# Attention by units of eight heads: two score banks and two transpose banks in place of three and one

## The chip, the cores and the metric

The kernel runs on one core of one Trainium2 chip. The core has a matrix engine, TensorE (PE in the rows; PEld is its weight load), and four others: VectorE (DVE), ScalarE (ACT), GpSimd (POOL) and SyncE (SP), which here only issues loads and stores. Each engine works through its own list of instructions in order, and semaphores tie the lists together. TensorE writes into eight PSUM banks of 128 x 512 fp32 values. The metric is the device time of one execution, in microseconds; less is better.

## What is computed

Eight layers follow each other on x (16 batches of 128 tokens, 256 wide): self-attention, cross-attention to a context of 128 tokens, a feed-forward layer; one cross-attention with 8 heads of 256 and a norm after it; then cross-attention, self-attention, cross-attention and feed-forward. Five of the eight are attention with 16 heads of 64:

```python
h = layernorm(x, g, b)
q = (h @ Wq).reshape(b, n, 16, 64)      # k, v from h or from the context
sim = jnp.einsum('bihd,bjhd->bhij', q, k) * scale
attn = jax.nn.softmax(sim, axis=-1)
out = jnp.einsum('bhij,bjhd->bihd', attn, v).reshape(b, n, 1024)
x = out @ Wo + bo + x
```

## The kernel before

**Tiling.** A layer is a phase. A phase runs over eight groups of two batches (256 tokens); `groups` writes group 0 out, loops over groups 1 to 5, and writes groups 6 and 7 out. Weights and activations of the dense products are split into a rounded and a low part, so that each product is three matmuls (`three`, L1235 to L1237); scores, transposes and the weighting of V are plain fp32.

**One group of attention.** Its 16 heads and two batches make eight quads: quad i holds four heads of batch i % 2. For each quad, TensorE computes scores (`scores`, L1317, two matmuls into a bank of psS), VectorE the row maxima (L931), ScalarE the four exponentials (L600), VectorE the reciprocals of their sums (L939), GpSimd the product with them (L500), TensorE four transposes into psT (L1272), VectorE the copy to PT (L944), and TensorE the weighting of V (`weigh`, L1342, four matmuls of 64 columns into psO). ScalarE (`round_o`, L607) and VectorE (`low_o`, L948) then split the result, and `merge` multiplies it with Wo (L1235 to L1237, psO<-WBh,Oh).

**What lies between.** While group g attends, TensorE computes q, k and v of the group after it in twelve pieces, k = 0 to 11: `project` for q (even k) and keys (odd k), `values` for the last four. They go to the two banks psG in turn; piece k waits (`free`) until piece k - 2 has been drained. Drains: q by `drain_q` on ScalarE, keys by `drain_k` on both (L970 on VectorE for keys 0 and 2), values by `drain_v` on both. K is kept as a tile that is zero-filled once, with the two heads of a pair in rows of their own. VectorE also works out the layer norm of the group two ahead, in 16 small parts (`norm_part`), two after each quad; part 0 is two BN_STATS, the last writes Z.

**The tail of a group** (`tail_order`): for a group whose next but one is of a cross-attention X0, M0, X1, C0, M1, C1; otherwise X0, M0, X1, M1. X is a transpose of normalised tokens (L1247), C one of the context (L1255), M the merge of one batch. Their psG uses go on counting from 12, and M counts as well: the VectorE addition of the residual (L955) frees it. The scores of the next group's quad 0 stand after X1.

**Banks.** psS has three, psT one, psO two, psG two. Quad i uses psS[i % 3] and PT[i % 2]. The feed-forward layers and the 8-head layer use the same banks.

**Groups.** There are 40 groups of attention: 38 compute the projections of a following attention group, two (the last ones before each feed-forward layer) do not. 22 of the 38 have the tail with C0 and C1, 16 the tail without.

## Time and profile before

| | |
|---|---|
| median of 3 runs | 2291.77 us (2288.55 to 2293.06) |
| span of the profiled execution | 2290.4 us |
| PE busy | 2214.4 us, 97% |
| PEld busy | 1937.6 us, 85% |
| DVE busy | 1429.5 us, 62% |
| ACT busy | 1199.0 us, 52% |
| POOL busy | 620.0 us, 27% |

Busy time is the sum of the recorded instructions of an engine, where overlapping ones count once. A matmul's recorded end is modelled, so that the step from one start to the next tells what it takes from the engine. In a timeline row the columns are the start, the time from first start to last end, the engine, line, operation, what is written and read, and how many instructions are merged; in square brackets is the idle time of the engine before it and who ended it.

### The profile page before, as it was taken

Reading aid. Unit: us, or ns where it says so; the run is one execution under the profiler, and the core shown is the slowest. Engines: PE = TensorE matmul, PEld = TensorE weight load, DVE = VectorE, ACT = ScalarE, POOL = GpSimd, SP = SyncE. Lnnn points to the kernel's source line nnn. Section 1 sums busy time; section 2 is a strip of 40 time slices with the busy share of each in tenths; the row PEclk is TensorE's granted clock in tenths of the full one; section 3 lists DMA queues with packets and bytes.
Section 4 is the critical chain, followed back from the end, with each engine's and each line's share of the span. In section 5 each row is a group of like instructions: output and inputs, shape, how many; then the busy total and the mean of one; then the engine's idle time right before and its main releaser. Section 6 shows DMA issues by size and latency. Waiting matters only on the chain.

```text
span 2290.4 us, 47001 instructions
## 1 busy us (share of the span) xinstructions
PE 2214.4 (97%) x16352; PEld 1937.6 (85%) x16352; DVE 1429.5 (62%) x3716; ACT 1199.0 (52%) x4182; POOL 620.0 (27%) x579
## 2 busy tenths in 40 slices
PE   7999999999989999999979999999999999999899
PEld 6888888888879968788768888888888888888899
DVE  6666676666656633444477666776666776666665
ACT  5555575656544434444436555565545655555443
POOL 3222242222234400110113222342212332223433
PEclk9999999999999999999989999999999999999999
DMA  3200001000021020000002000011000010000000
GB/s 132 79 0 0 0 6 61 10 5 9 1 82 52 1 74 10 5 9 5 10 5 84 5 9 5 1 43 37 0 0 1 6 65 5 9 5 1 6 14 19
DMA packets 37104, 49.87 MB, mean 22 GB/s; under 512 B 10369, under 2 KB 31873, under 8 KB 35713
## 3 DMA queue, kind: packets, MB, share of 16 engines
q1 hardware_dynamic: 36562, 47.20, 6.6%
q8 instruction: 68, 1.11, 0.2%
q10 hardware_dynamic: 432, 1.21, 0.2%
q14 instruction: 42, 0.34, 0.0%
HBM read 46.31 MB, written 2.10 MB: 21 GB/s over the span
## 4 chain that ended last, share of the span: by engine, by line
PE 92%; DVE 5%; ACT 1%; DMA 1%; issue 1%; POOL 0%; SPq 0%; DVEq 0%; POOLq 0%; ACTq 0%
PE psS L1317 13%; PE psG L1235 11%; PE psG L1236 9%; PE psG L1237 9%; PE psO L1342 8%; PE psT L1272 7%; PE psO L1235 5%; PE psO L1237 5%; PE psO L1236 5%; PE psS L1235 2%; PE psS L1236 2%; PE psS L1237 2%; PE psS L1434 1%; PE psS L1438 1%; PE psO L1458 1%; PE psG L1247 1%
## 5 line engine op out<-in xcount | busy, mean ns | idle before, releaser
L500 POOL TENSOR_TENSOR Pr<-Pr,rsum 128x512 f32<-128x512 f32 x352 | 366.4, 1041 | 1431.7 <-DVE rsum L939 1431.7
L600 ACT ACTIVATE Pr<-psS,negmax 128x128 f32<-128x128 f32 x1408 | 499.1, 369 | 361.1 <-DVE negmax L931 360.7
L1235 PE MATMUL psG<-hTh,WAh 128*128 128x256 f32 x1088 | 350.5, 322 | 9.4 <-DVE hTl L899 5.3
L1317 PE MATMUL psS<-big 128*128 128x256 f32 x1280 | 347.0, 394 | 0.0
L931 DVE TENSOR_REDUCE negmax<-psS 128x4 f32<-128x512 f32 x352 | 241.6, 687 | 140.7 <-PE psS L1317 98.8
L944 DVE COPY PT<-psT 128x512 f32<-128x512 f32 x320 | 219.7, 686 | 152.1 <-PE psT L1272 148.1
L1237 PE MATMUL psG<-hTh,WAl 128*128 128x256 f32 x1088 | 308.9, 284 | 0.0
L1236 PE MATMUL psG<-hTl,WAh 128*128 128x256 f32 x1088 | 308.7, 284 | 0.0
L600 ACT ACTIVATION_READ_ACCUMULATOR Pr<-psS,negmax 128x1 f32 x1408 | 290.2, 206 | 0.0
L1235 PE MATMUL psO<-WBh,Oh 128*128 128x256 f32 x896 | 266.4, 297 | 4.3 <-DVE Ol L948 4.3
L1317 PEld LDWEIGHTS psS<-big 128*128 128x128 f32 x1280 | 219.6, 191 | 44.8 <-issue 23.3
L1237 PE MATMUL psO<-WBh,Ol 128*128 128x256 f32 x896 | 256.8, 287 | 0.0
L1236 PE MATMUL psO<-WBl,Oh 128*128 128x256 f32 x896 | 256.8, 287 | 0.0
L1235 PEld LDWEIGHTS psG<-hTh,WAh 128*128 128x128 f32 x1088 | 208.8, 192 | 20.5 <-issue 9.6
L1272 PE MATMUL psT<-ident,Pr 128*128 128x128 f32 x1408 | 213.2, 274 | 9.5 <-POOL Pr L500 7.1
L1236 PEld LDWEIGHTS psG<-hTl,WAh 128*128 128x128 f32 x1088 | 209.1, 192 | 5.1
L1342 PE MATMUL psO<-PT,big 128*64 128x128 f32 x2560 | 210.4, 285 | 0.9 <-DVE PT L944 0.9
L1237 PEld LDWEIGHTS psG<-hTh,WAl 128*128 128x128 f32 x1088 | 208.5, 192 | 0.0
L1272 PEld LDWEIGHTS psT<-ident,Pr 128*128 128x128 f32 x1408 | 163.6, 140 | 33.7 <-POOL Pr L500 14.2
L1342 PEld LDWEIGHTS psO<-PT,big 128*64 128x64 f32 x2560 | 133.2, 136 | 62.4 <-issue 54.2
L1235 PEld LDWEIGHTS psO<-WBh,Oh 128*128 128x128 f32 x896 | 174.9, 195 | 8.3 <-issue 5.8
L1236 PEld LDWEIGHTS psO<-WBl,Oh 128*128 128x128 f32 x896 | 175.2, 196 | 0.4
(177 smaller groups left out, 4699.4 us busy)
## 6 DMA issues: line engine op xcount, KB each, us to landing
cRaw<-in_ctx SPq DMA_DIRECT2D x32, 192.0 KB, 2.4
raw<-in_L_xattn_Wq SPq DMA_DIRECT2D x3, 1024.0 KB, 4.8
raw<-in_L_xattn_Wo SPq DMA_DIRECT2D x3, 1024.0 KB, 11.2
raw<-in_L_xattn_a_Wq SPq DMA_DIRECT2D x2, 1024.0 KB, 5.7
raw<-in_L_xattn_a_Wo SPq DMA_DIRECT2D x2, 1024.0 KB, 14.2
cRaw<-in_ctx SPq DMA_DIRECT2D x32, 64.0 KB, 2.2
raw<-in_L_xattn_ff_Wp SPq DMA_DIRECT2D x1, 2048.0 KB, 7.7
raw<-in_L_xattn_Wq SPq DMA_DIRECT2D x1, 2048.0 KB, 7.6
```

What stands on the lines that cost most here:

```text
L500: pool.tensor_tensor(p4, p4, rsum[:, i % 4, :].unsqueeze(2).to_broadcast([P, 4, P]), ALU.mult).then_inc(p_ready, 1)
L600: ins = act.activation(Pr[:, i % 4, h * P:(h + 1) * P], scores[:, h * P:(h + 1) * P], ACT.Exp, bias=negmax[:, i % 4, h:h + 1], accum_out=e ...
L931: dve.reduce_max(negmax[:, i % 4, :], scores, AX_X, negate=True).then_inc(max_ready, 1)
L944: dve.tensor_copy(PT[:, i % 2, :], psT[:, :]).then_inc(pt_ready, 1)
L1235: pe.matmul(ps, lh, rh, start=start, stop=False)
L1236: pe.matmul(ps, lh, rl, start=False, stop=False)
L1237: return pe.matmul(ps, ll, rh, start=False, stop=stop)
L1247: ins = pe.transpose(psG[k % 2][:, c * P:(c + 1) * P], Z[:, b, c * P:(c + 1) * P], ident[:, :])
L1272: ins = pe.transpose(psT[:, h * P:(h + 1) * P], Pr[:, i % 4, h * P:(h + 1) * P], ident[:, :])
L1317: ins = pe.matmul(psS[i % 3][:, p * GT:(p + 1) * GT], Q[:, f, b * P:(b + 1) * P], K[:, f, b, :, :].rearrange("p e n -> p (e n)"), start=Tr ...
L1342: ins = pe.matmul(psO[j % 2][e * HD:(e + 1) * HD, at:at + P], V[:, b, (4 * j + h) * HD:(4 * j + h + 1) * HD], PT[:, i % 2, h * P:(h + 1) * P],
L1434: pe.matmul(ps[:, p * GT:(p + 1) * GT], TT[:, H1 + 2 * j + p, tok], cB[:, b, :, :].rearrange("p e n -> p (e n)"), start=False, stop=False, ...
```

## The change

psS keeps two banks, psT gets two. Two quads (eight heads' worth of work, four heads in both batches) form a unit, and a group has four units. TensorE issues the scores of a whole unit together, one unit ahead; it alternates three projection pieces with the two quads' transposes, and then weighs both quads in one run. The scores of the next group's unit 0 move from inside the tail to its front, and both exponentials of it into the tail on ScalarE. The two drains of the last values piece wait until the group's weighting is done. `merge` may begin when three of the four parts of its input are there. ScalarE, VectorE and the counts on semaphores are rewritten to match. The phases without 16 heads keep their order on the same eight banks.

The diff, cut to its core; drains that only move along are left out:

```diff
-        psS = [ctx.enter_context(nc.psum_tensor(f"psS{i}", [P, 512], F32)) for i in range(3)]
-        psT = ctx.enter_context(nc.psum_tensor("psT", [P, 512], F32))
+        psS = [ctx.enter_context(nc.psum_tensor(f"psS{i}", [P, 512], F32)) for i in range(2)]
+        psT = [ctx.enter_context(nc.psum_tensor(f"psT{i}", [P, 512], F32)) for i in range(2)]
         psO = [ctx.enter_context(nc.psum_tensor(f"psO{i}", [P, 512], F32)) for i in range(2)]
         psG = [ctx.enter_context(nc.psum_tensor(f"psG{i}", [P, 512], F32)) for i in range(2)]
-        hidden_ps = psS + [psT]
+        hidden_ps = psS + psT
+        l1_ps = psS + psT[1:]
...
+            def drain_v(ph, half, use, weighed=0):
                 act.wait_ge(g_full, use + 1)
+                if opened(weighed):
+                    act.wait_ge(pv_done, weighed)
...
+                for j in range(UNITS):
+                    if j:
+                        round_o(ph, g, j - 1)
+                    if j + 1 < UNITS:
+                        exps(ph, g, 2 * j + 2, psS[0])
+                    if proj and j == 0:
+                        drain_q(proj[0], 0, ub)
+                    if proj and j == 1:
+                        drain_k(1, ub + 3)
+                    if proj and j == 2:
+                        drain_q(proj[0], 3, ub + 6)
+                    if proj and j == 3:
+                        drain_v(proj[0], 0, ub + 9)
+                    if j + 1 < UNITS:
+                        exps(ph, g, 2 * j + 3, psS[1])
+                    if proj and j == 0:
+                        drain_q(proj[0], 1, ub + 2)
...
+                round_o(ph, g, 3)
                 if proj:
-                    drain_q(proj[0], 0, ub)
-                for i in range(8):
-                    if i + 2 < 8:
-                        exps(ph, g, i + 2, psS[(i + 2) % 3])
-                    if opens(g) and i in (1, 3):
-                        round_b(ph, i // 2)
-                    if proj and i in (1, 3, 5):
-                        drain_q(proj[0], (i + 1) // 2, ub + i + 1)
-                    if proj and i in (2, 6):
-                        drain_k(i // 2 if i == 6 else 1, ub + i + 1)
-                    if i in (2, 4, 6):
-                        round_o(ph, g, i // 2 - 1)
-                    if proj and i == 7:
-                        drain_v(proj[0], 0, ub + 9)
-                    if left == 0 and attends(ph + 1) and i in (1, 3):
-                        if i == 1:
-                            act.wait_ge(g_full, uses_before(ph, g))
-                        round_chunk(ph + 1, 4 + i // 2)
-                    if left == 1 and i >= 6:
-                        if i == 6:
-                            act.wait_ge(raw_loaded, raw_due(ph + 1))
-                            act.wait_ge(g_full, ub + 8)
-                        round_chunk(ph + 1, i - 6)
+                    drain_v(proj[0], 1, ub + 11, quads_behind(ph, g))
...
-                    if n == 3 and proj:
-                        exps(*proj, 0, psS[0])
+                    if n < 2 and proj:
+                        exps(*proj, n, psS[n])
...
                 own_writes(ph, g)
                 reciprocals(ph, g, 0)
-                score_maxima(ph, g, 1)
-                for i in range(8):
-                    if i + 2 < 8:
-                        score_maxima(ph, g, i + 2)
-                    if i + 1 < 8:
-                        reciprocals(ph, g, i + 1)
-                    if i in (3, 5, 7):
-                        low_o(ph, g, (i - 3) // 2)
-                    if proj and i in (0, 4):
-                        drain_k(i // 2, ub + i + 1)
-                    drain_turned(ph, g, i)
-                    if proj and i == 6:
-                        drain_v(proj[0], 0, ub + 8)
+                reciprocals(ph, g, 1)
+                def norms(i):
                     if nxt:
                         norm_part(*nxt, 2 * i)
                         norm_part(*nxt, 2 * i + 1)
+                for j in range(UNITS):
+                    if j + 1 < UNITS:
+                        score_maxima(ph, g, 2 * j + 2)
+                        score_maxima(ph, g, 2 * j + 3)
+                    if j:
+                        low_o(ph, g, j - 1)
+                    drain_turned(ph, g, 2 * j)
+                    if j + 1 < UNITS:
+                        reciprocals(ph, g, 2 * j + 2)
+                    if proj and j == 0:
+                        drain_k(0, ub + 1)
+                    norms(2 * j)
+                    drain_turned(ph, g, 2 * j + 1)
+                    if j + 1 < UNITS:
+                        reciprocals(ph, g, 2 * j + 3)
+                    if proj and j == 1:
+                        drain_k(2, ub + 5)
+                    if proj and j == 2:
+                        drain_v(proj[0], 0, ub + 8)
+                    norms(2 * j + 1)
                 if proj:
-                    drain_v(proj[0], 1, ub + 10)
+                    drain_v(proj[0], 1, ub + 10, quads_behind(ph, g))
                 low_o(ph, g, 3)
+                if proj:
+                    score_maxima(*proj, 0)
...
-                    if n == 2 and proj:
-                        score_maxima(*proj, 0)
+                    if n == 0 and proj:
+                        score_maxima(*proj, 1)
...
+                ps = psT[0 if KIND[ph] == L1 else i % 2]
                 pe.wait_ge(p_ready, qb + i + 1)
-                if i >= 1:
+                if KIND[ph] == L1 and i >= 1:
                     pe.wait_ge(pt_ready, qb + i)
                 for h in range(4):
-                    ins = pe.transpose(psT[:, h * P:(h + 1) * P], Pr[:, i % 4, h * P:(h + 1) * P], ident[:, :])
+                    ins = pe.transpose(ps[:, h * P:(h + 1) * P], Pr[:, i % 4, h * P:(h + 1) * P], ident[:, :])
                 ins.then_inc(t_full, 1)
...
+            def scores(ph, g, j):
+                if ph or j or not opens(g):
+                    pe.wait_ge(exp_done, quads_before(ph, g) + 2 * j)
+                for b in range(2):
+                    for p in range(2):
+                        f = 2 * j + p
+                        ins = pe.matmul(psS[b][:, p * GT:(p + 1) * GT], Q[:, f, b * P:(b + 1) * P],
+                                        K[:, f, b, :, :].rearrange("p e n -> p (e n)"), start=True, stop=True)
+                    ins.then_inc(s_full, 1)
...
+                def piece(k):
+                    if proj and k < 8:
+                        project(proj[0], k // 2, k, free, k % 2 == 1)
+                    elif proj:
+                        values(proj[0], k % 2, (k - 8) // 2, k, free)
+                def weigh(j):
+                    pe.wait_ge(pt_ready, qb + 2 * j + 2)
+                    if j < 2:
                         pe.wait_ge(g_drained[j], hb)
                         pe.wait_ge(g_drained[1 - j], hb)
-                    if b == 0 and j >= 2:
+                    else:
                         pe.wait_ge(o_drained, ob + j - 1)
-                    for h in range(4):
-                        e, at = h % 2, b * GT + (h // 2) * P
-                        ins = pe.matmul(psO[j % 2][e * HD:(e + 1) * HD, at:at + P],
-                                        V[:, b, (4 * j + h) * HD:(4 * j + h + 1) * HD], PT[:, i % 2, h * P:(h + 1) * P],
-                                        start=True, stop=True)
-                    ins.then_inc(pv_done, 1)
+                    for b in range(2):
+                        for p in range(2):
+                            for e in range(2):
+                                at, h = (2 * b + p) * P, 4 * j + 2 * p + e
+                                ins = pe.matmul(psO[j % 2][e * HD:(e + 1) * HD, at:at + P],
+                                                V[:, b, h * HD:(h + 1) * HD], PT[:, b, (2 * p + e) * P:(2 * p + e + 1) * P],
+                                                start=True, stop=True)
+                                if b and p:
+                                    ins.then_inc(pv_done, 1)
                 def merge(b):
                     pe.wait_ge(wb_split, wb_due(ph, B_CHUNKS[ph]))
-                    pe.wait_ge(o_drained, ob + 4)
+                    pe.wait_ge(o_drained, ob + 3)
                     for f in range(PAIRS):
+                        if f == 6:
+                            pe.wait_ge(o_drained, ob + 4)
                         o = slice(b * CH + f * P, b * CH + (f + 1) * P)
                         w = slice(f * D, (f + 1) * D)
                         ins = three(psO[b][:, 0:D], Oh[:, o], Ol[:, o], WBh[:, w], WBl[:, w], f == 0, f == PAIRS - 1)
                     ins.then_inc(g_full, 1)
-                scores(ph, g, 1)
+                for j in range(UNITS):
+                    if j + 1 < UNITS:
+                        scores(ph, g, j + 1)
+                    if proj and opens(g) and opening_uses(ph) and j == 0:
+                        pe.wait_ge(g_drained[1], hb)
+                    piece(3 * j)
+                    turn_probabilities(ph, g, 2 * j)
+                    piece(3 * j + 1)
+                    turn_probabilities(ph, g, 2 * j + 1)
+                    piece(3 * j + 2)
+                    weigh(j)
                 if proj:
-                    if opens(g) and opening_uses(ph):
-                        pe.wait_ge(g_drained[1], hb)
-                    project(proj[0], 0, 0, free, False)
-                for i in range(8):
-                    if i + 2 < 8:
-                        scores(ph, g, i + 2)
-                    if proj and i < 7:
-                        project(proj[0], (i + 1) // 2, i + 1, free, i % 2 == 0)
-                    if proj and i == 6:
-                        values(proj[0], 0, 0, 8, free)
-                    if proj and i == 7:
-                        values(proj[0], 1, 0, 9, free)
-                    turn_probabilities(ph, g, i)
-                    if i >= 1:
-                        weigh(i - 1)
-                if proj:
-                    values(proj[0], 0, 1, 10, free)
-                weigh(7)
-                if proj:
-                    values(proj[0], 1, 1, 11, free)
+                    scores(*proj, 0)
                 for n, use in enumerate(tail_order(nxt)):
```

**Where instructions stand.** Three places, in a cross-attention phase. TensorE in the first unit: `PT,big` is the weighting, `psS<-big` the scores. Before, quad 0 is weighed after the transposes of quad 1:

```order
L1272 MATMUL psT<-ident,Pr 128x128 [waits pt_ready,p_ready]
L1272 MATMUL psT<-ident,Pr 128x128 x3
L1342 MATMUL psO<-PT,big 64x128 [waits g_drained1,g_drained0,pt_ready]
L1342 MATMUL psO<-PT,big 64x128 x3
L1317 MATMUL psS<-big 128x256 [waits exp_done]
L1317 MATMUL psS<-big 128x256
L1235 MATMUL psG<-cTh,WAh 128x256 [waits g_drained1,wa_split]
L1236 MATMUL psG<-cTl,WAh 128x256
```

Now the third projection piece ends, and both quads are weighed together, before the scores of unit 2 and the next piece:

```order
L1274 MATMUL psG<-hTl,WAh 128x256
L1275 MATMUL psG<-hTh,WAl 128x256
L1388 MATMUL psO<-PT,big 64x128 [waits g_drained1,g_drained0,pt_ready]
L1388 MATMUL psO<-PT,big 64x128 x7
L1352 REGISTER_ALU
L1356 MATMUL psS<-big 128x256 [waits exp_done]
L1356 MATMUL psS<-big 128x256 x3
L1273 MATMUL psG<-cTh,WAh 128x256 [waits g_drained1,wa_split]
```

The weighting, which waited for the copy of the quad before, now waits for the copy of the quad whose transposes stand one piece ahead of it. VectorE at the start of a group, from the first reciprocal on; `big<-psG` is the drain of key piece 0, BN_STATS the start of the layer norm. Before:

```order
L939 RECIPROCAL rsum<-esum 128x4 [waits exp_done,g_drained1,g_drained0]
L931 TENSOR_REDUCE negmax<-psS 128x4 [waits s_full] x2
L939 RECIPROCAL rsum<-esum 128x4 [waits exp_done]
L970 COPY big<-psG 64x4x128 [waits g_full]
L970 COPY big<-psG 64x4x128
L944 COPY PT<-psT 128x512 [waits t_full]
L872 BN_STATS stats<-X 128x6 x2
L834 TENSOR_TENSOR sa<-stats 128x2 [waits ln_step]
L835 TENSOR_TENSOR sa<-stats 128x2
L836 TENSOR_TENSOR sa<-stats 128x2
L931 TENSOR_REDUCE negmax<-psS 128x4 [waits s_full]
L939 RECIPROCAL rsum<-esum 128x4 [waits exp_done]
```

Now:

```order
L961 RECIPROCAL rsum<-esum 128x4 [waits exp_done,g_drained1,g_drained0]
L961 RECIPROCAL rsum<-esum 128x4 [waits exp_done]
L952 TENSOR_REDUCE negmax<-psS 128x4 [waits s_full] x2
L966 COPY PT<-psT 128x512 [waits t_full]
L961 RECIPROCAL rsum<-esum 128x4 [waits exp_done]
L992 COPY big<-psG 64x4x128 [waits g_full]
L992 COPY big<-psG 64x4x128
L893 BN_STATS stats<-X 128x6 x2
L855 TENSOR_TENSOR sa<-stats 128x2 [waits ln_step]
L856 TENSOR_TENSOR sa<-stats 128x2
L857 TENSOR_TENSOR sa<-stats 128x2
L966 COPY PT<-psT 128x512 [waits t_full]
```

The copy of quad 0 (PT, first) moves ahead of the key drain, and the copy of quad 1 (PT, second) stands behind the key drain and the first norm parts. TensorE in the tail, between M0 and M1; `ident,Z` is X1, `ident,cRaw` is C0. Before:

```order
L1245 REGISTER_ALU [waits g_drained0]
L1247 MATMUL psG<-ident,Z 128x128 [waits z_ready]
L1247 MATMUL psG<-ident,Z 128x128
L1317 MATMUL psS<-big 128x256 x2
L1252 ISA
L1255 MATMUL psG<-ident,cRaw 128x128 [waits g_drained1,context_loaded]
L1255 MATMUL psG<-ident,cRaw 128x128
L1235 MATMUL psO<-WBh,Oh 128x256 [waits o_drained,wb_split]
```

Now:

```order
L1283 REGISTER_ALU [waits g_drained0]
L1285 MATMUL psG<-ident,Z 128x128 [waits z_ready]
L1285 MATMUL psG<-ident,Z 128x128
L1290 ISA
L1293 MATMUL psG<-ident,cRaw 128x128 [waits g_drained1,context_loaded]
L1293 MATMUL psG<-ident,cRaw 128x128
L1273 MATMUL psO<-WBh,Oh 128x256 [waits o_drained,wb_split]
```

The scores between X1 and C0 are gone from here; C0, which waits for g_drained1, follows X1 at once.

## Rows read from the trace of the kernel before

**Rows 1.** Busy time by stretch: us, busy (count) per engine, clock, DMA share, GB/s.

```profile
370.00:600.00 230.00, 229.77 (x1744) 200.74 (x1742) 155.02 (x391) 131.91 (x498) 60.99 (x55) 1.00 0.07 21
...
640.00:660.00 20.00, 16.55 (x128) 12.79 (x125) 10.02 (x20) 8.92 (x41) 6.54 (x7) 0.91 0.01 1
```

**Rows 2.** Timeline of TensorE in one group: pieces, transposes, weighting, scores.

```profile
402.17 0.47 PE L1235 MATMUL psG<-cTh,WAh 128*128 128x256 f32 x1
...
403.55 0.60 PE L1272 MATMUL psT<-ident,Pr 128*128 128x128 f32 x4
403.99 1.03 PE L1317 MATMUL psS<-big 128*128 128x256 f32 x4
404.67 0.47 PE L1235 MATMUL psG<-hTh,WAh 128*128 128x256 f32 x1
...
406.28 0.60 PE L1272 MATMUL psT<-ident,Pr 128*128 128x128 f32 x4
406.81 0.66 PE L1342 MATMUL psO<-PT,big 128*64 128x128 f32 x8
407.40 1.13 PE L1317 MATMUL psS<-big 128*128 128x256 f32 x4
408.18 0.47 PE L1235 MATMUL psG<-cTh,WAh 128*128 128x256 f32 x1
...
420.97 0.39 PE L1235 MATMUL psG<-cTh,WAh 128*128 128x256 f32 x1
421.19 0.28 PE L1236 MATMUL psG<-cTl,WAh 128*128 128x256 f32 x1
421.31 0.28 PE L1237 MATMUL psG<-cTh,WAl 128*128 128x256 f32 x1
```

**Rows 3.** The same timeline: the group's start, its tail, the next start.

```profile
399.20 1.03 PE L1317 MATMUL psS<-big 128*128 128x256 f32 x4
...
433.33 0.38 PE L1247 MATMUL psG<-ident,Z 128*128 128x128 f32 x2
433.55 1.03 PE L1317 MATMUL psS<-big 128*128 128x256 f32 x4
434.42 0.38 PE L1255 MATMUL psG<-ident,cRaw 128*128 128x128 f32 x2
...
437.73 1.03 PE L1317 MATMUL psS<-big 128*128 128x256 f32 x4
```

**Rows 4.** Timeline of VectorE in the same group's first unit.

```profile
403.75 1.39 DVE L970 COPY big<-psG 64x512 f32<-64x512 f32 x2 [0.42 <-PE psG L1287]
405.17 0.69 DVE L944 COPY PT<-psT 128x512 f32<-128x512 f32 x1
405.78 0.74 DVE L872 BATCH_NORM_STATS2 stats<-X 128x6 f32 x2
...
406.78 0.69 DVE L931 TENSOR_REDUCE negmax<-psS 128x4 f32<-128x512 f32 x1
```

**Rows 5.** Timeline of VectorE in its tail.

```profile
433.75 0.42 DVE L955 TENSOR_TENSOR X<-psO,XB 128x256 f32 x1 [0.91 <-PE psG L1247]
```

**Rows 6.** Timelines of TensorE and ScalarE where the first attention opens.

```profile
39.31 0.38 PE L1235 MATMUL psG<-hTh,WAh 128*128 128x256 f32 x1 [0.93 <-DVE hTl L899]
...
39.90 0.37 ACT L600 ACTIVATE Pr<-psS,negmax 128x128 f32<-128x128 f32 x1 [2.33 <-DVE negmax L931]
...
40.25 0.36 ACT L600 ACTIVATE Pr<-psS,negmax 128x128 f32<-128x128 f32 x1
```

**Rows 7.** Timeline of TensorE in a group without projections.

```profile
633.82 1.89 PE L1317 MATMUL psS<-big 128*128 128x256 f32 x8
...
655.65 0.36 PE L1235 MATMUL psO<-WBh,Oh 128*128 128x256 f32 x1 [1.51 <-DVE Ol L948]
```

**Rows 8.** Timelines of GpSimd and VectorE: a small operation beside a product.

```profile
407.63 1.04 POOL L500 TENSOR_TENSOR Pr<-Pr,rsum 128x512 f32<-128x512 f32 x1 [1.94 <-DVE rsum L939]
...
408.04 0.65 DVE L839 TENSOR_SCALAR means<-sa 128x2 f32<-128x2 f32 x1
```

More of the change, by code:

```diff
@@ L397, in opens, with opened @@
             return isinstance(g, int) and g == 0
+        def opened(count):
+            return not (isinstance(count, int) and count == 0)
         def groups(eng, body, ph):
@@ L628, in drain_k @@
                 ins.then_inc(g_drained[1], 1)
-            def drain_v(ph, half, use):
+            def drain_v(ph, half, use, weighed=0):
                 act.wait_ge(g_full, use + 1)
+                if opened(weighed):
+                    act.wait_ge(pv_done, weighed)
                 act.activation(V[:, 1, half * 512:(half + 1) * 512], psG[1][:, :], ACT.Copy,
@@ new lines, in attention @@
+                for j in range(UNITS):
[16 more added lines that the diff above has]
+                    if proj and j == 1:
+                        drain_q(proj[0], 2, ub + 4)
+                    if proj and j == 2:
+                        drain_k(3, ub + 7)
+                    if opens(g) and j < 2:
+                        round_b(ph, j)
+                    if left == 0 and attends(ph + 1) and j < 2:
+                        if j == 0:
+                            act.wait_ge(g_full, uses_before(ph, g))
+                        round_chunk(ph + 1, 4 + j)
@@ L681, in attention @@
+                if left == 1:
+                    act.wait_ge(raw_loaded, raw_due(ph + 1))
+                    act.wait_ge(g_full, ub + 8)
+                    round_chunk(ph + 1, 0)
+                    round_chunk(ph + 1, 1)
+                round_o(ph, g, 3)
+                if proj:
+                    drain_v(proj[0], 1, ub + 11, quads_behind(ph, g))
                 if left == 1:
                     round_chunk(ph + 1, 2)
-                round_o(ph, g, 3)
-                if proj:
-                    drain_v(proj[0], 1, ub + 11)
@@ L934, in score_maxima @@
                 dve.wait_ge(s_full, quads_before(ph, g) + i + 1)
[L935 removed]
+                ps = l1_ps[i % 3] if KIND[ph] == L1 else psS[i % 2]
+                maxima(ph, g, i, ps[:, :].rearrange("p (h n) -> p h n", h=4))
             def reciprocals(ph, g, i):
@@ L972, in drain_k, with drain_v @@
                 ins.then_inc(g_drained[k], 1)
-            def drain_v(ph, half, use):
+            def drain_v(ph, half, use, weighed=0):
                 dve.wait_ge(g_full, use + 1)
+                if opened(weighed):
+                    dve.wait_ge(pv_done, weighed)
                 dve.tensor_scalar(V[:, 0, half * 512:(half + 1) * 512], psG[0][:, :], V_SCALE[ph], None,
@@ L1307, in values @@
                 ins.then_inc(g_full, 1)
-            def scores(ph, g, i):
-                b, j = i % 2, i // 2
-                if i >= 3:
-                    pe.wait_ge(exp_done, quads_before(ph, g) + i - 2)
-                for p in range(2):
-                    f = 2 * j + p
-                    ins = pe.matmul(psS[i % 3][:, p * GT:(p + 1) * GT], Q[:, f, b * P:(b + 1) * P],
-                                    K[:, f, b, :, :].rearrange("p e n -> p (e n)"), start=True, stop=True)
-                ins.then_inc(s_full, 1)
+            def scores(ph, g, j):
[7 more added lines that the diff above has]
+                    ins.then_inc(s_full, 1)
             def attention(ph, g, left):
@@ L1384, in attention @@
                         turn(*nxt, int(use[1]), p0 + n, free)
-                    if n == 2 and proj:
-                        scores(*proj, 0)
             def mlp(ph, g, left):
```

28 lines of the change are left out of this document (14 added, 14 removed).

## The prediction

> **What bounds the kernel now.** I read the busy time by stretch first, then TensorE's timeline over one group, and last what the other engines do at the two places where the change orders them anew. In 230 us of steady attention TensorE is busy for 229.77 us at full granted clock, VectorE for 155, ScalarE for 132 [rows 1]. So TensorE sets the time, and the reader should look at the steps from start to start there. A group with the context tail lasts from 399.20 to 437.73, 38.53 us, with no gap [rows 3]. Two things can change that: what the switches between kinds of work cost TensorE, and waits where there were none.
>
> **Part 1: fewer runs of 64-column weighting.** Four transposes take 403.99 - 403.55 = 0.44 us with scores behind them, but 406.81 - 406.28 = 0.53 with weighting behind them; scores take 404.67 - 403.99 = 0.68, but 408.18 - 407.40 = 0.78 after weighting [rows 2]. Going in costs 0.09, going out 0.10. A run of one quad takes 407.40 - 406.81 = 0.59 [rows 2]. What a second quad adds to a run isn't shown: at least half of the transposes' 0.44 (four pairs, the pair's matmuls almost together), at most 0.59. I take 0.44, since each pair streams 128 columns as a transpose does. A joined run then saves 0.09 + 0.10 + 0.15 = 0.34; four units give 1.36 us a group.
>
> **Part 2: more switches into the split products.** Their step is 421.31 - 421.19 = 0.12, and the first step after weighting 421.19 - 420.97 = 0.22, so 0.10 for the switch [rows 2]. Before, transposes are followed by scores or weighting; now all eight have a projection piece behind them. That adds eight switches. After scores, the piece of ten matmuls takes 403.55 - 402.17 = 1.38, which is 0.18 over ten steps, but the scores before it are 0.18 shorter than four steps of their own (0.68 against 0.87 ahead of C0, 434.42 - 433.55) [rows 2, 3]: joining the scores of two quads gains nothing. For a switch behind transposes the bounds are 0 and 0.18; the nearest row, weighting, says 0.10. Cost 0.8 a group. Net of parts 1 and 2: -0.6 a group (-2.1 to +0.1), times 38 is -23 us.
>
> **Part 3: the copy of the second quad is late.** This is the term that decides. The weighting of unit 0 now needs PT of quad 1. VectorE reaches that copy only behind the key drain and the first norm parts. Key piece 0 (piece 1) ends at 403.55, the drain starts at 403.75, the next operation at 405.17, the norm parts run from 405.78 to 406.78, and the copy takes 0.69 [rows 2, 4]. From the end of piece 1 that makes 0.20 + 1.42 + 1.00 + 0.69 = 3.31 us. TensorE has in that time the transposes of quad 1 (0.44), piece 2 (twelve steps of 0.12 and the switch, 1.54) and the switch into weighting (0.09): 2.07 us. It waits 1.24, with some 0.05 for the semaphore 1.3 us. Nothing covers this: behind the waiting weighting stand the scores of unit 2 and piece 3, in order. Before, the same drain and norm parts delayed only quad 0, whose copy was needed a full piece later. The maxima and exponentials behind this come earlier than TensorE asks for them, since it is late itself. Units 1 to 3 have no drain between their two copies, and by the same sums 0.1 to 0.5 us are left there. 38 groups times 1.3 is +49 us. If bn_stats or the drain ran half hidden it would be 0.6 a group; if the drain were also later, 1.8.
>
> **Part 4: the tail.** C0 needs the psG bank whose last counted use is M0, freed by the residual addition. That ran from 433.75 for 0.42 us, to 434.17, 0.84 after X1 began at 433.33; X1 itself takes 0.22, and the 0.87 us of scores covered the rest [rows 3, 5]. Those scores now stand ahead of X0, so TensorE waits about 0.84 + 0.03 (a semaphore) - 0.22 = 0.65 us. C1 would come next: ScalarE now does two sets of exponentials (2.8 us, below) before X1's and C0's drains, and I get C0 drained 3.7 us after X1 starts; C1 is due 0.65 + 0.22 + 0.22 + 2.95 = 4.0 us after X1, with M1's 24 steps of 0.12 and a switch for the last term. It just fits. 22 groups times 0.65 is +14 us. The new wait of the values drains for the end of the weighting lies under the scores of unit 0 (twice 0.86 us), and its bank is used again only behind these; ScalarE and VectorE have 1.4 us for two operations of 0.7. Nothing. `merge` starting at three parts saves nothing where the fourth was ready.
>
> **Part 5: openings, ends, groups without projections.** When the first attention opens, the first piece starts at 39.31, the exponentials at 39.90 with 0.35 from one to the next, 1.38 for four [rows 6]. With two score banks the scores of unit 1, and the first piece behind them, must wait for both sets: 39.90 + 2 x 1.38 = 42.66, so 3.4 us later. At the second opening, after the 8-head layer, VectorE is the late one anyway: +1. The two groups without projections last 655.65 - 633.82 = 21.83 us [rows 7]. Now a unit there is bounded by scores until their end, maxima and two sets, 1.03 + 0.69 + 2.76 = 4.5 us [rows 3, 4, 6], then 4 us for the last quad's product, transposes and weighting; with a start some 3 us later, since VectorE's tail queue is longer, I get about 20: -2 each, -4 in all. At the four ends of phases ScalarE rounds weights and GpSimd subtracts; the waits of 2 to 4 us there are partly the same ones and partly longer ahead of C1. I put zero, within 8 either way.
>
> **The sum.** Against the profiled execution: 2290.4 - 23 + 49 + 14 + 4.4 - 4 = 2331 us span. The median of the runs shown is 1.4 us above that span, so 2332 us; I also count 2 us for granted-clock losses in the longer waits of the phase ends (below) and say 2334.
>
> **A rule weighed against a row.** The product on GpSimd runs from 407.63 for 1.04 us, and VectorE's small operation at 408.04 takes 0.65 us, until the product has ended [rows 8]; three of its kind fit between the end of BN_STATS, 405.78 + 0.74, and 406.78 [rows 4]. So a small norm part can hold up a copy behind it. The Trainium skill, SBUF — State Buffer, "SBUF: two separate sides", says that the port pair these two engines share is an exclusive lock for a whole instruction, also for VectorE operations with two SBUF inputs. By that rule all norm parts could be held; that is the third rival.
>
> **Rivals.**
> *The wait is hidden and the switches win.* If the copy of quad 1 comes in time, or its wait overlaps the switch into weighting, parts 1, 2, 4 and 5 remain: 2291.8 - 23 + 14 + 0.4 = 2283 us; with the gain of parts 1 and 2 at its best, 2240. For it: VectorE is busy for two thirds of the time only [rows 1]. Against it: the order of its list, which no idle time elsewhere changes. It decides once the wait is under 0.3 us a group. 8%.
> *The clock falls in the new holes.* In the stretch from 640 to 660, with holes of 1 to 2 us, the mean granted clock is 0.91 [rows 1]: 9% of 20 us at half clock costs 1.8 us. TensorE idled there before the level fell from 2.4 to 1.2 GHz. If each of the 38 waits of 1.3 us did that, +68 us: 2400. Against it: most holes of such a size in that stretch passed without it. 5%.
> *The thin covers of units 1 to 3 tear.* A norm part held for up to 1 us ahead of the second copy there eats the 0.1 to 0.5 us left: +0.5 to +1 a group, 2353 to 2372. For it rows 8; against it, the product starts mostly after these parts. 15%.
> *The change doesn't do what it says:* a compiler could order engines' lists otherwise; the lists above exclude it.
>
> **Chances.** Forecast 72%, its own range 2310 to 2356 (a third of a unit's switch bound and the ends' 8 us). Rivals 8, 5 and 15%. The range for eight in ten: 2304 to 2364. A measurement can tell about 0.2%, 4.6 us, from no change. Slower by more 0.89, within 0.04, faster by more 0.07; the last two come from the first rival and the low end of the forecast.
>
> **What would show it.** In TensorE's rows: weighting in runs of 16 records of about 1.02 us; a first step of 0.22 in pieces behind transposes; a gap of about 1.3 us ahead of the weighting of unit 0 alone, ended by VectorE's PT; a gap of about 0.65 ahead of C0, ended by the residual addition; groups of 39.9 us (context tail) in place of 38.5. The two clock levels should change only at the ends of phases. I am wrong if the gap in unit 0 is missing, if gaps open in units 1 to 3, or if the switch behind transposes costs over 0.2 us.

## The result, and the profile after

The changed kernel takes 2311.03 us (median of 4 runs, 2309.71 to 2316.12), the kernel before 2290.96 us on the same chip: ratio 1.009, 95% interval 1.0075 to 1.0104. It is slower by 20 us, where 42 were forecast. The profiled execution has a span of 2314.1 us, 23.7 above that of before.

In the same 230 us as [rows 1] TensorE is no longer busy without a break (columns as there):

```profile
370.00:600.00 230.00, 218.37 (x1705) 196.38 (x1704) 160.57 (x389) 126.89 (x485) 61.78 (x56) 1.00 0.07 21
```

It works 95% of the time, at full clock. The waits of TensorE (us in total, times, longest):

```profile
PE psO L1388 <- DVE PT L966: 67.3, 46, 1.8
PE psG L1293 <- DVE X L977: 12.2, 22, 0.6
```

These are the two waits of parts 3 and 4. 38 of the 46 are the weighting of unit 0; the other eight lie in the two groups without projections. Now TensorE's timeline in one group of the same phase as [rows 2], first unit, then the tail and the next start:

```profile
410.26 1.91 PE L1356 MATMUL psS<-big 128*128 128x256 f32 x8
...
413.43 0.60 PE L1311 MATMUL psT<-ident,Pr 128*128 128x128 f32 x4
413.79 0.36 PE L1273 MATMUL psG<-cTh,WAh 128*128 128x256 f32 x1
413.99 0.28 PE L1274 MATMUL psG<-cTl,WAh 128*128 128x256 f32 x1
...
415.42 0.36 PE L1273 MATMUL psG<-hTh,WAh 128*128 128x256 f32 x1
...
418.56 1.09 PE L1388 MATMUL psO<-PT,big 128*64 128x128 f32 x16 [1.47 <-DVE PT L966]
...
445.32 0.38 PE L1285 MATMUL psG<-ident,Z 128*128 128x128 f32 x2
446.31 0.41 PE L1293 MATMUL psG<-ident,cRaw 128*128 128x128 f32 x2 [0.61 <-DVE X L977]
...
449.65 1.08 PE L1356 MATMUL psS<-big 128*128 128x256 f32 x4
```

The group lasts 449.65 - 410.26 = 39.39 us, against 38.53 [rows 3]. The last piece of unit 0 starts at 415.42 and the weighting at 418.56, 3.14 us later; where nothing waits (below) the same two lie 1.61 apart, so the wait is 1.53. C0 follows X1 by 0.99, not 0.22: 0.77. And four transposes take 413.79 - 413.43 = 0.36, not 0.44 as ahead of scores; the step after them is 0.20. VectorE in the same unit, and its residual addition in the tail:

```profile
415.27 1.39 DVE L992 COPY big<-psG 64x512 f32<-64x512 f32 x2 [0.42 <-PE psG L1326]
416.69 0.75 DVE L893 BATCH_NORM_STATS2 stats<-X 128x6 f32 x2
...
417.81 0.69 DVE L966 COPY PT<-psT 128x512 f32<-128x512 f32 x1
...
445.74 0.42 DVE L977 TENSOR_TENSOR X<-psO,XB 128x256 f32 x1 [0.46 <-PE psG L1285]
```

The chain of part 3 stands here: key drain 1.42 us, norm parts 417.81 - 416.69 = 1.12 (1.00 in [rows 4]), copy 0.69. The weighting starts 0.75 after the copy does.

The first opening, TensorE, then ScalarE (compare [rows 6]), and TensorE's stretch at its end, clock in the third column from the end:

```profile
39.63 1.89 PE L1356 MATMUL psS<-big 128*128 128x256 f32 x8
45.98 3.35 PE L1356 MATMUL psS<-big 128*128 128x256 f32 x8 [4.46 <-ACT Pr L611]
48.77 0.78 PE L1273 MATMUL psG<-hTh,WAh 128*128 128x256 f32 x1
```

```profile
43.03 0.37 ACT L611 ACTIVATE Pr<-psS,negmax 128x128 f32<-128x128 f32 x1 [2.33 <-DVE negmax L952]
```

```profile
46.00:49.50 3.50, 3.50 (x10) 2.87 (x11) 0.96 (x3) 1.11 (x7) 2.26 (x2) 0.57 0.00 0
```

The first piece starts 9.5 us later than before. The scores of unit 0 themselves start 3.14 later (36.49 before), which isn't the change: in the kernels below, whose lists are the same up to there, they start anywhere from 36.38 to 38.97. From 32 to 36 us the granted clock is 0.60 here, after 3.14 us without work, and 1.00 before and in e2. Such an opening may be why the two spans lie 23.7 apart and the medians 20; no run separates that. What the change adds is 48.77 - 39.63 = 9.14 against 39.31 - 36.49 = 2.82, so 6.3 us: both sets of exponentials, and then the scores of unit 1 themselves, 2.79 us long since the granted clock there is 0.57 after 4.46 us without work (2.4 to 1.2 GHz, between which the stretch's mean lies).

The first group without projections, TensorE:

```profile
647.39 1.89 PE L1356 MATMUL psS<-big 128*128 128x256 f32 x8
...
656.34 1.04 PE L1311 MATMUL psT<-ident,Pr 128*128 128x128 f32 x8
659.15 1.09 PE L1388 MATMUL psO<-PT,big 128*64 128x128 f32 x16 [1.77 <-DVE PT L966]
660.17 1.99 PE L1356 MATMUL psS<-big 128*128 128x256 f32 x8
...
669.57 0.39 PE L1273 MATMUL psO<-WBh,Oh 128*128 128x256 f32 x1
```

22.18 us against 21.83 [rows 7]. A unit is transposes and both copies, 2.81 with 1.77 of it a wait, then weighting 1.02, then scores 1.83: TensorE has nothing left to lay beside the copies.

The last group but one of a cross-attention phase became shorter: 647.39 - 607.37 = 40.02 us against 42.01 before, and the same in all three such phases. TensorE's stretch inside the merge of batch 0, before and after:

```profile
625.00:629.00 4.00, 3.75 (x19) 3.59 (x18) 2.49 (x5) 1.75 (x3) 0.00 (x0) 0.58 0.01 4
```

```profile
641.00:644.00 3.00, 3.00 (x26) 2.93 (x25) 2.96 (x6) 2.70 (x11) 0.00 (x0) 1.00 0.01 3
```

Before, X0 started at 624.75 behind a wait of 1.85 us for a values drain, the first product of M0 waited 0.25 more, and the granted clock fell. Now that wait is 1.35, with the scores ahead of it, and the clock holds. From X0 to X1 it was 629.87 - 624.75 = 5.12 us and is 644.25 - 640.82 = 3.43; M0 alone takes 629.87 - 625.44 = 4.43 against 644.25 - 641.01 = 3.24. So 1.19 of the 1.99 is the clock, and most of the rest the waits.

### The profile page after: what moved, and what is told of

It reads as the page before. It is cut to its first block and busy times, and to the rows that moved or that the text cites. A ratio compares the mean times of both kernels' runs of the same rounds, so it can differ in the third digit from the quotient of the medians.

```text
span 2314.1 us, 46872 instructions
## 1 busy us (share of the span) xinstructions
PE 2163.8 (94%) x16352; PEld 1935.1 (84%) x16352; DVE 1471.6 (64%) x3716; ACT 1190.1 (51%) x4182; POOL 618.5 (27%) x579
## 5 line engine op out<-in xcount | busy, mean ns | idle before, releaser
L611 ACT ACTIVATE Pr<-psS,negmax 128x128 f32<-128x128 f32 x1376 | 486.7, 371 | 223.7 <-DVE negmax L952 222.6
L1273 PE MATMUL psG<-hTh,WAh 128*128 128x256 f32 x1088 | 340.3, 313 | 8.6 <-DVE hTl L920 4.5
L1356 PE MATMUL psS<-big 128*128 128x256 f32 x1280 | 319.7, 393 | 6.8 <-ACT Pr L611 6.8
L952 DVE TENSOR_REDUCE negmax<-psS 128x4 f32<-128x512 f32 x344 | 233.9, 687 | 108.6 <-PE psS L1356 73.8
L1356 PEld LDWEIGHTS psS<-big 128*128 128x128 f32 x1280 | 232.6, 191 | 54.2 <-issue 20.4
L1273 PE MATMUL psO<-WBh,Oh 128*128 128x256 f32 x896 | 261.0, 291 | 0.0
L618 ACT ACTIVATE Oh<-psO 128x512 fp32r<-128x512 f32 x160 | 95.6, 597 | 310.4 <-PE psO L1388 310.4
L1388 PE MATMUL psO<-PT,big 128*64 128x128 f32 x2560 | 175.1, 279 | 67.3 <-DVE PT L966 67.3
```

What stands on the lines that cost most here:

```text
L611: ins = act.activation(Pr[:, i % 4, h * P:(h + 1) * P], scores[:, h * P:(h + 1) * P], ACT.Exp, bias=negmax[:, i % 4, h:h + 1], accum_out=e ...
L618: act.activation(o_parts(Oh, o), psO[o % 2][:, :].rearrange("p (b n) -> p b n", b=2), ACT.Copy).then_inc(o_rounded, 1)
L952: dve.reduce_max(negmax[:, i % 4, :], scores, AX_X, negate=True).then_inc(max_ready, 1)
L1273: pe.matmul(ps, lh, rh, start=start, stop=False)
L1356: ins = pe.matmul(psS[b][:, p * GT:(p + 1) * GT], Q[:, f, b * P:(b + 1) * P], K[:, f, b, :, :].rearrange("p e n -> p (e n)"), start=True, ...
L1388: ins = pe.matmul(psO[j % 2][e * HD:(e + 1) * HD, at:at + P], V[:, b, h * HD:(h + 1) * HD], PT[:, b, (2 * p + e) * P:(2 * p + e + 1) * P], ...
```

## The experiments

All are edits of the changed kernel. The kernel before, run beside them, took 2290.4 us (first four), 2291.2 (next four) and 2291.0 (last). A "steady group" is the time from one group's scores to the next group's, away from a phase's ends: before 39.86 us (self-attention) and 38.52 (with context tail), after 40.02 and 39.42.

**e1: the first norm parts behind the copy, the key drain still ahead.**

```diff
                     if proj and j == 0:
                         drain_k(0, ub + 1)
-                    norms(2 * j)
+                    if j:
+                        norms(2 * j)
                     drain_turned(ph, g, 2 * j + 1)
                     if j + 1 < UNITS:
                         reciprocals(ph, g, 2 * j + 3)
+                    if j == 0:
+                        norms(0)
```

> The changed kernel with the first norm parts moved behind the copy of quad 1, the key drain still ahead of it. Theory (VectorE's order makes the weighting of unit 0 wait 1.53 us in each of 38 groups): the copy starts when the drain ends, 1.12 us earlier, and the wait shrinks to about 0.4 us: 43 us less than the changed kernel, about 2268 us. Rival (the gap is only where TensorE's lateness shows, something else is late next): the gap moves to another place and the time stays within 10 us of 2311.

Measured 2283.3 us (ratio 0.9968, 0.9956 to 0.9981). The wait falls from 1.53 to about 0.4:

```profile
407.22 0.60 PE L1314 MATMUL psT<-ident,Pr 128*128 128x128 f32 x4
409.59 1.10 PE L1391 MATMUL psO<-PT,big 128*64 128x128 f32 x16 [0.34 <-DVE PT L966]
```

Steady groups are 38.89 and 38.30, 1.12 shorter each, which is just the 1.12 of the norm parts. The total moved less, 28 us where 43 were expected. Most of the rest lies in eight groups that are the first or the last of a phase and don't shrink (one takes 40.06 us, 39.42 in the changed kernel); e3 shows one mechanism.

**e2: the key drain behind the copy, the norm parts ahead of it.**

```diff
                     if j + 1 < UNITS:
                         reciprocals(ph, g, 2 * j + 2)
-                    if proj and j == 0:
-                        drain_k(0, ub + 1)
                     norms(2 * j)
                     drain_turned(ph, g, 2 * j + 1)
                     if j + 1 < UNITS:
                         reciprocals(ph, g, 2 * j + 3)
+                    if proj and j == 0:
+                        drain_k(0, ub + 1)
```

> The changed kernel with the key drain moved behind the copy of quad 1, the norm parts still ahead of it. Theory: the norm parts end before the transposes of quad 1 matter much, the copy ends about 0.4 us before TensorE asks for it, the whole 1.53 us go: 58 us less, about 2253 us. Rival (the drained psG bank comes late instead, and piece 3 waits): under 30 us less, with gaps ahead of piece 3.

Measured 2264.19 us (ratio 0.9883, 0.9867 to 0.99). Two lines moved past one copy turn the slower kernel into a faster one. TensorE in unit 0, a self-attention group:

```profile
162.65 0.47 PE L1273 MATMUL psG<-hTh,WAh 128*128 128x256 f32 x1
...
166.13 0.60 PE L1311 MATMUL psT<-ident,Pr 128*128 128x128 f32 x4
166.49 0.36 PE L1273 MATMUL psG<-hTh,WAh 128*128 128x256 f32 x1
...
168.10 1.09 PE L1388 MATMUL psO<-PT,big 128*64 128x128 f32 x16
```

Transposes 0.36, piece of twelve 1.61, no wait ahead of the weighting. Steady groups are 38.49 and 37.90, 1.53 below the changed kernel: the wait, whole. The total fell by 47 us, and 58 were expected. In the profiled executions some 4 us of the gap are in the last groups of three phases, which fall by only 0.2 (twice) and 0.15 us, and some 1 us in the very first group. Another 4.7 lie behind the projections: from the last group's scores to the end e2 takes 183.5 us at a mean granted clock of 0.94, the changed kernel 178.8 at 0.98. The self-attention group, which has no wait left, is 39.86 - 38.49 = 1.37 below before. That is the price of parts 1 and 2 together.

**e3: both behind.**

```diff
-                    if proj and j == 0:
-                        drain_k(0, ub + 1)
-                    norms(2 * j)
+                    if j:
+                        norms(2 * j)
                     drain_turned(ph, g, 2 * j + 1)
...
+                    if proj and j == 0:
+                        drain_k(0, ub + 1)
+                    if j == 0:
+                        norms(0)
```

> The changed kernel with both the key drain and the first norm parts behind the copy of quad 1. Theory: as with the drain alone, 58 us less, about 2253 us, and within 3 us of that run, since nothing is left to gain once the wait is gone. Rival: the two together delay the maxima of unit 2, and the time is 10 us or more above the run with the drain alone.

Measured 2273.46 us (ratio 0.9932, 0.9915 to 0.9948): steady groups as in e2, and yet 9 us more, where within 3 was expected. It lies in the first groups of phases (40.08 us where e2 has 37.93, and in three others 1.7 to 2.3 us more than e2). There ScalarE rounds weights and GpSimd subtracts. GpSimd, VectorE and TensorE in e3:

```profile
367.42 2.38 POOL L504 TENSOR_TENSOR WBl<-raw,WBh 128x1024 fp32r<-128x1024 f32 x1 [1.16 <-ACT WBh L630]
```

```profile
367.57 2.25 DVE L860 TENSOR_SCALAR means<-sa 128x2 f32<-128x2 f32 x1
```

```profile
373.64 0.36 PE L1276 MATMUL psG<-cTh,WAh 128*128 128x256 f32 x1 [1.43 <-ACT big L637]
```

An operation on two columns takes 2.25 us, until GpSimd's is over; behind it maxima, exponentials and the key drain on ScalarE come late, and TensorE waits 1.43. In e2 the same subtraction meets the maxima, which read PSUM, and they take their usual time:

```profile
366.34 2.38 POOL L504 TENSOR_TENSOR WBl<-raw,WBh 128x1024 fp32r<-128x1024 f32 x1 [0.78 <-ACT WBh L630]
```

```profile
366.80 0.69 DVE L952 TENSOR_REDUCE negmax<-psS 128x4 f32<-128x512 f32 x1 [0.56 <-PE psS L1356]
```

That is the third rival's mechanism, at the phases' starts instead of in every group. The Trainium skill, SBUF — State Buffer, "SBUF: two separate sides", has VectorE and GpSimd lock the port pair that they share for a whole instruction, whichever comes first; these rows agree.

**e4: X1 ahead of M0 in the tail, to give C0 its cover back.**

```diff
-    return ["X0", "M0", "X1", "C0", "M1", "C1"] if KIND[nxt[0]] == CROSS else ["X0", "M0", "X1", "M1"]
+    return ["X0", "X1", "M0", "C0", "M1", "C1"] if KIND[nxt[0]] == CROSS else ["X0", "X1", "M0", "M1"]
```

> The changed kernel with the tail in the order X0, X1, M0, C0, M1, C1 (without context: X0, X1, M0, M1), so that C0's bank was used last by X1 and not by M0. Theory (C0 waits for the residual addition, 0.77 us in 22 groups): 17 us less, about 2294 us. Rival (the exponentials on ScalarE or VectorE's list keep C1 or the next group late anyway): under 5 us less.

Measured 2321.34 us (ratio 1.0129, 1.0112 to 1.0146), 10 us slower instead of 17 faster. TensorE's C0, then ScalarE's drain of X1:

```profile
447.75 0.44 PE L1293 MATMUL psG<-ident,cRaw 128*128 128x128 f32 x2 [1.14 <-DVE hTl L920]
```

```profile
445.64 0.83 ACT L584 ACTIVATE hTh<-psG,norm_cols 128x128 fp32r<-128x128 f32 x2
```

C0's bank is now X1's, and X1, which TensorE issued at 443.15, is drained by ScalarE from 445.64 on only, behind a set of exponentials, and by VectorE after that. The wait was exchanged for a longer one.

**e5: e3 with the tail of e4.**

```diff
-    return ["X0", "M0", "X1", "C0", "M1", "C1"] if KIND[nxt[0]] == CROSS else ["X0", "M0", "X1", "M1"]
+    return ["X0", "X1", "M0", "C0", "M1", "C1"] if KIND[nxt[0]] == CROSS else ["X0", "X1", "M0", "M1"]
...
+                    if j == 0:
+                        norms(0)
```

> The changed kernel with key drain and norm parts behind the copy of quad 1, and the tail in the order X0, X1, M0, C0, M1, C1. Theory: the two waits are independent, 58 and 17 us go: about 2236 us, below the kernel before by 55 us. Rival: one hides the other, 2253 us or more.

Measured 2277.42 us (ratio 0.9936, 0.9919 to 0.9952). A miss for the same reason: groups with the context tail are 38.37 us, 0.47 above e3.

**e6: two more norm parts ahead of the copy**, to see whether the path is priced one for one.

```diff
                     norms(2 * j)
+                    if j == 0:
+                        norms(1)
                     drain_turned(ph, g, 2 * j + 1)
...
-                    norms(2 * j + 1)
+                    if j:
+                        norms(2 * j + 1)
```

> The changed kernel with two more norm parts (four small operations) ahead of the copy of quad 1. Theory: each microsecond on VectorE there is one on TensorE, 0.5 us a group: 19 us more, about 2330 us. If these operations are held by a product on GpSimd, up to 1.0 us a group, 38 us more. Rival (the gap has another cause): no change.

Measured 2363.23 us (ratio 1.0308, 1.0291 to 1.0326). That is 52 us above the changed kernel, where 19 or at most 38 were expected. Steady self-attention groups grow by 0.53, as expected, but 16 of the 38 groups grow by about 2.15. Two groups that follow each other (clock third from the end), and TensorE in the second:

```profile
170.32:210.87 40.55, 38.55 (x303) 34.95 (x301) 25.67 (x65) 21.16 (x82) 9.56 (x9) 1.00 0.00 0
210.87:253.04 42.17, 40.17 (x302) 36.22 (x301) 25.66 (x65) 21.18 (x82) 9.56 (x9) 0.96 0.00 0
```

```profile
219.92 1.98 PE L1391 MATMUL psO<-PT,big 128*64 128x128 f32 x16 [2.00 <-DVE PT L966]
221.82 2.74 PE L1359 MATMUL psS<-big 128*128 128x256 f32 x8
```

After the same wait of 2.00 us the granted clock fell in one group and not in the other; where it falls the weighting takes 1.90 instead of 1.02 and the group 1.62 us more. That is the second rival, 0.5 us of waiting away: with waits of 1.47 none of the changed kernel's steady groups shows it. At 1.47 us the wait counts one for one; at 2.00 us it costs more in some groups. Where between them that begins was not tried.

**e7: e5 with the weighting of three units cut in two by the scores.**

```diff
+                scores(ph, g, 1)
                 for j in range(UNITS):
-                    if j + 1 < UNITS:
-                        scores(ph, g, j + 1)
...
-                    weigh(j)
-                if proj:
-                    scores(*proj, 0)
+                    weigh(j, (0,))
+                    if j + 2 < UNITS:
+                        scores(ph, g, j + 2)
+                    elif j + 1 == UNITS and proj:
+                        scores(*proj, 0)
+                    weigh(j, (1,))
```

> The run e5 with the weighting of the two quads of a unit parted by the scores that otherwise follow it, in three of the four units. Theory (a joined run saves 0.34 us): three times 0.34 in 38 groups, 39 us more than e5, about 2275 us. Rival (the gain came from the transposes' or scores' side): within 8 us of e5.

Measured 2350.25 us (ratio 1.0258, 1.0241 to 1.0275).

```profile
424.41 0.66 PE L1392 MATMUL psO<-PT,big 128*64 128x128 f32 x8
425.00 1.99 PE L1359 MATMUL psS<-big 128*128 128x256 f32 x8
426.92 0.66 PE L1392 MATMUL psO<-PT,big 128*64 128x128 f32 x8
...
428.81 0.38 PE L1314 MATMUL psT<-ident,Pr 128*128 128x128 f32 x2
```

Cut, the stretch from weighting to transposes takes 4.40 us; in e5 it is 412.77 - 408.73 = 4.04. One cut costs 0.36, close to the 0.34 of part 1: the price of a run is confirmed. Three cuts in 38 groups make 41 us, against 39 expected; the total is 73 us above e5. The other 32 over e5 are waits that the cuts bring about in the tail (X waits for a VectorE drain 38 times, 37.8 us in all, in e5 5 times and 5.8 us), not prices of a run.

**e8: e5 with both transposes behind the second piece**, four switches into split products fewer.

```diff
                     piece(3 * j)
-                    turn_probabilities(ph, g, 2 * j)
                     piece(3 * j + 1)
+                    turn_probabilities(ph, g, 2 * j)
                     turn_probabilities(ph, g, 2 * j + 1)
                     piece(3 * j + 2)
```

> The run e5 with the transposes of both quads of a unit behind each other, after the second piece: four switches from transposes into split products in a group, not eight. If such a switch costs 0.10 us, as I had priced it: 15 us less than e5, about 2221 us. If it costs nothing, as the changed kernel's steps suggest (transposes 0.355 in place of 0.44, first step 0.2): within 4 us of e5.

Measured 2335.45 us (ratio 1.0187, 1.017 to 1.0204). The total is 58 us above e5, where 15 less or within 4 was expected, and it can't be read as a switch's price: the copies are due earlier, and the weighting waits 58 times in place of e2's 8, up to 3.8 us. A unit without a wait can:

```profile
166.90 0.47 PE L1276 MATMUL psG<-hTh,WAh 128*128 128x256 f32 x1
...
169.96 1.04 PE L1314 MATMUL psT<-ident,Pr 128*128 128x128 f32 x8
172.35 1.09 PE L1391 MATMUL psO<-PT,big 128*64 128x128 f32 x16
```

From the first piece to the weighting it is 172.35 - 166.90 = 5.45 us, with one switch behind transposes; in e2, with two, the first piece starts at 162.65 and the weighting at 168.10, also 5.45. The extra switch costs nothing.

**e9: e2, with the tail X0, C0, M0, X1, M1, C1.** C0 then uses a bank that nothing in the tail has used ahead of it, and the exponentials stand behind its drain.

```diff
-    return ["X0", "M0", "X1", "C0", "M1", "C1"] if KIND[nxt[0]] == CROSS else ["X0", "M0", "X1", "M1"]
+    return ["X0", "C0", "M0", "X1", "M1", "C1"] if KIND[nxt[0]] == CROSS else ["X0", "M0", "X1", "M1"]
...
-                    if n < 2 and proj:
-                        exps(*proj, n, psS[n])
+                    if n == 1 and proj:
+                        exps(*proj, 0, psS[0])
+                        exps(*proj, 1, psS[1])
...
                 if proj:
                     score_maxima(*proj, 0)
+                    score_maxima(*proj, 1)
...
-                    if n == 0 and proj:
-                        score_maxima(*proj, 1)
```

> The run e2 (key drain behind the copy of quad 1) with another tail: X0, C0, M0, X1, M1, C1, both maxima ahead of the tail's turns and both sets of exponentials behind the drain of C0. No transpose then waits for the residual addition, and no turn that TensorE waits for stands behind exponentials. Theory: 0.77 us in 22 groups go, 17 us less than e2, about 2247 us, and a steady group with context takes 37.1 us. Rival (the tail is bounded by ScalarE, as the first other order of the tail showed): X1 or C1 waits for its bank and the time stays within 5 us of 2264.

Measured 2246.79 us (5 runs, 2242.62 to 2248.44; ratio 0.9799, 0.9786 to 0.9813). It beats both kernels, the one before by 44 us, and 2247 were expected. That it fits so closely is luck in part: the steady groups fall by 0.7, which makes 15 us in 22 groups. Groups at the phases' starts and ends differ from e2 by up to 2.6 us, both ways, and the stretch from the last group's scores to the end took 4 us less (179.5 against 183.5).

```profile
394.79 1.90 PE L1356 MATMUL psS<-big 128*128 128x256 f32 x8
...
425.21 0.38 PE L1285 MATMUL psG<-ident,Z 128*128 128x128 f32 x2
425.43 0.38 PE L1293 MATMUL psG<-ident,cRaw 128*128 128x128 f32 x2
...
431.96 1.99 PE L1356 MATMUL psS<-big 128*128 128x256 f32 x8
```

```profile
370.00:600.00 230.00, 229.97 (x1811) 208.49 (x1810) 166.05 (x406) 134.22 (x524) 61.59 (x57) 1.00 0.07 21
```

The group is 431.96 - 394.79 = 37.17 us, C0 follows at once, and TensorE is again busy all through, with about 4% more matmuls in the same 230 us than in [rows 1].

## Why the prediction was right and wrong

The sign was right and so was the reason given for it, the late copy; the size was twice too large. The step that failed is **part 2, the 0.10 us for each of eight new switches behind transposes**. They cost nothing. As behind scores, where the prediction had seen it, the first step is 0.08 longer and the run ahead of it shorter by as much: transposes take 0.36 ahead of a split product and 0.44 ahead of scores. The weighting ahead of a piece, from which I took the price, has no such return. And the row that settles it was in the trace of the kernel before; I had looked for it only in the attention phases. There, in a feed-forward phase, four transposes stand ahead of a split product:

```profile
714.89 0.60 PE L1247 MATMUL psG<-ident,Z 128*128 128x128 f32 x4
715.24 0.36 PE L1235 MATMUL psO<-WBh,Oh 128*128 128x256 f32 x1
715.44 0.28 PE L1236 MATMUL psO<-WBl,Oh 128*128 128x256 f32 x1
```

0.35 for four transposes, 0.20 for the next step: together 0.55, and four transposes ahead of scores plus a plain step of 0.12 are 0.56. The forecast's 0.8 a group over 38 groups is 30 us that weren't there. The first step itself was forecast well (0.22 said, 0.20 measured); what was left out is that the transposes ahead of it end sooner.

Point by point, with the groups as the traces give them:

| part | forecast, us | measured, us |
|---|---|---|
| 1 and 2, runs and switches | -23 | -52 (38 x 1.37, from e2) |
| 3, copy of quad 1 late | +49 | +58 (38 x 1.53) |
| 4, C0 | +14 | +17 (22 x 0.77) |
| 5, first opening | +3.4 | +6.3 |
| 5, second opening | +1 | about +1 (a group of 46.97 against 45.60) |
| 5, two groups without projections | -4 | +0.7 |
| 5, ends of phases | 0 within 8 | about -10 (the rest; 6 of it in the three groups of 40.02) |
| ahead of the first scores | none | +3.1, not the change's |
| sum, against the span | +41 | +23.7 |

The misses partly cancel. Parts 1 and 2 came out 29 us lower than forecast and the phases' ends about 10; part 3, part 4, the first opening and the groups without projections together about 20 higher. That the total missed by no more is luck.

- *Part 1* was right: a joined run saves 0.34 (e7: 0.36 for cutting one), and e2's 1.37 a group is four times 0.34. The two quads' weighting takes 1.02; the forecast's 0.59 + 0.44 is 1.03.
- *Part 3* was right in its place, its releaser and its mechanism: e1 takes 1.12 off the path and gets back 1.12, e2 takes more than the wait and gets the wait. It was 0.23 too small: the cover was 1.97 (0.36 and 1.61) and not 2.07, and the norm parts took 1.12, not 1.00.
- *Part 4*: wait 0.77, not 0.65, right in place and releaser. e9 removes it and groups fall by 0.7 more than in e2. That C1 just fits held.
- *Part 5*: the opening left out that the scores of unit 1 themselves, at a granted clock of 0.57, stand ahead of the first piece. In the groups without projections I let scores overlap the copies; in order they can't. At the ends of phases, zero was too pessimistic, and so were the 2 us set aside for the granted clock: one group at the end of each of the three cross-attention phases takes about 40.02 instead of 42.01, 1.19 of the 1.99 because the clock, which fell there before, now holds. That is read from the two traces; no run took it apart. The other 4 us lie in the groups where a phase ends and the next begins, and their cause is left open.
- *Rivals.* The copy wasn't in time, so the first didn't happen, but e2 makes its case: 2264 where it was put at 2283, 19 lower. The 30 us of part 2 weren't there, and the openings and the groups without projections took part of them back. The 2240 given for its best case doesn't follow from its own terms: 2291.8 - 38 x 2.1 + 14.4 is 2226. The clock held in the steady groups; e6 shows that it would have been next. Units 1 to 3 didn't tear, and the hold-up by GpSimd did appear in e1 (2.36 us beside a subtraction of 2.36) and e3, at phase starts.

## What to carry to other kernels

A joined run that saves TensorE time pays only if what the later half needs is copied in time: list what stands ahead of that copy on its engine, add it up against TensorE's cover, and move what isn't urgent behind it; here that order was worth 47 us and the tail's another 17. Price a switch between kinds of matmul by both rows, the one ahead and the one behind, and search all phases of the trace for the very pair before taking a neighbour's price. When a wait is moved by changing an order, look up which bank or tile comes before it now, and behind what its drain stands.

## What the runs showed of the hardware

- The switch from fp32 transposes to split products costs the engine nothing net (0.55 against 0.56 us), while entering and leaving 64-column weighting costs 0.09 and 0.10; cutting a joined run in two, which adds both, cost 0.36 in e7.
- After a wait of 2.00 us the granted clock fell from 2.4 toward 1.2 GHz in some groups and not in others of the same kernel, for 1.62 us each; after waits of 1.47 in none of the steady groups. Before the change it also fell after waits of 1.85 and 0.25 close together, at the end of three phases.
- A VectorE operation on two columns took 2.25 us beside a GpSimd operation of 2.38 on SBUF; a reduction from PSUM beside the same operation took its usual 0.69.
